# Silu through tanh: half * (tanh(half) + 1) inside an attention kernel

**Trace summary.** One profiled execution on the slowest core, in us unless ns is written; L12 is line 12 of the kernel. 1 busy time (PEld: TensorE's weight loads), 2 busy tenths in 40 slices (PEclk: granted clock), 3 DMA queues, 4 the chain that ended last, 5 costly groups with the idle time before them and its releaser, 6 DMA issues.

```text
span 672.5 us, 7871 instructions
## 1 busy us (share of the span) xinstructions
PE 573.2 (85%) x2938; PEld 276.2 (41%) x2938; DVE 439.0 (65%) x891; ACT 346.4 (52%) x408; POOL 66.7 (10%) x86
## 2 busy tenths in 40 slices
PE   3528789999999989999998988998989998866965
PEld 2214343333533444354334435553434434314664
DVE  5246855766599949768995866778767876313542
ACT  3112164546567656547666643754667454761430
POOL 2030050000000402000020400000620100001100
PEclk9769779999999979999998978999779999996887
DMA  6379930647100030303020000010002000000001
GB/s 183 78 194 216 272 105 0 144 116 165 33 24 26 1 74 1 74 0 74 22 53 24 2 24 1 1 57 0 25 1 79 10 2 0 2 0 1 0 1 63
DMA packets 18557, 36.14 MB, mean 54 GB/s; under 512 B 3956, under 2 KB 10476, under 8 KB 17496
## 3 DMA queue, kind: packets, MB, share of 16 engines
q1 hardware_dynamic: 18432, 35.62, 21.0%
q10 hardware_dynamic: 88, 0.02, 0.0%
HBM read 20.50 MB, written 14.70 MB: 52 GB/s over the span
## 4 chain that ended last, share of the span: by engine, by line
PE 61%; DVE 23%; ACT 5%; DMA 4%; issue 4%; SPq 3%; POOL 0%; POOLq 0%; DVEq 0%
PE bank L851 16%; PE bank L740 14%; DVE halfmax L972 14%; PE bank L719 9%; PE sT L719 4%; PE sT L832 4%; PE bank L792 3%; PE bank L761 2%; PE bank L754 2%; ACT prob L683 2%; DVE stats L903 2%; PE bank L749 1%; DVE xs L1016 1%; PE bank L813 1%; DMA qs<-stack_rows 1%
## 5 line engine op out<-in xcount | busy, mean ns | idle before, releaser
L972 DVE TENSOR_REDUCE halfmax<-bank 128x1 f32<-128x512 f32 x512 | 319.6, 684 | 88.2 <-PE bank L740 86.3
L683 ACT ACTIVATE prob<-sT 128x1024 f32<-128x1024 f32 x256 | 247.9, 1024 | 151.0 <-PE sT L832 150.2
L740 PE MATMUL bank<-ks,qs 50*128 50x512 f32 x512 | 196.1, 501 | 43.2 <-DVE halfmax L972 20.2
L740 PEld LDWEIGHTS bank<-ks,qs 50*128 50x128 f32 x512 | 79.6, 191 | 174.6 <-DVE halfmax L972 105.9
L851 PE MATMUL bank<-prob,vp 128*17 128x512 f32 x1024 | 140.0, 619 | 0.4 <-ACT prob L683 0.4
L832 PE MATMUL sT<-qs,ks 52*128 52x512 f32 x512 | 99.7, 424 | 14.1 <-ACT prob L683 9.6
L547 POOL TENSOR_TENSOR rstd<-var,neghalf 128x4 f32<-128x4 f32 x14 | 14.2, 1014 | 546.3 <-DVE var L913 546.3
L832 PEld LDWEIGHTS sT<-qs,ks 52*128 52x128 f32 x512 | 53.8, 193 | 31.1 <-ACT prob L683 19.5
L719 PE MATMUL bank<-w,hT 128*128 128x256 f32 x144 | 39.3, 409 | 0.0
L719 PEld LDWEIGHTS bank<-w,hT 128*128 128x128 f32 x144 | 27.0, 204 | 15.5 <-DVE halfmax L972 12.3
L851 PEld LDWEIGHTS bank<-prob,vp 128*17 128x17 f32 x1024 | 17.1, 96 | 34.6 <-issue 23.8
(11 more groups left out here) (131 smaller groups left out, 474.7 us busy)
## 6 DMA issues: line engine op xcount, KB each, us to landing
stack_rows<-late SPq DMA_DIRECT2D x16, 512.0 KB, 6.7
ks<-stack_rows SPq DMA_DIRECT2D x16, 384.0 KB
qs<-stack_rows SPq DMA_DIRECT2D x32, 192.0 KB, 3.4
stack_rows<-late SPq DMA_DIRECT2D x16, 256.0 KB, 5.7
out_x<-xs SPq DMA_DIRECT2D x4, 512.0 KB, 2.9
xs<-in_x SPq DMA_DIRECT2D x4, 256.0 KB, 3.9
xs<-in_x SPq DMA_DIRECT2D x2, 512.0 KB, 5.9
late<-in_L_cond_emb_w SPq DMA_DIRECT2D x1, 1024.0 KB, 8.7
```

The costliest lines, as they stand in the source:

```text
L683: act.activation(prob[:, c % 2, 2 * u:2 * u + 2, :].rearrange("p j n -> p (j n)"), sT[u][:, :], ACT.Exp).then_inc(exp_done, 1)
L740: last = pe.matmul(o, qs[rows, s % SLOTS, c, t * P:(t + 1) * P], ks[rows, hg, c, half * HALF:(half + 1) * HALF], start=True, stop=True)
L972: dve.tensor_reduce(halfmax[:, s % 2, r, half:half + 1], o, axis=AX.X, op=ALU.max, negate=True).then_inc(u.done, 1)
```

**Starting point.**

| | before |
|---|---|
| time, median of 3 runs | 676.3 us (672.86 to 678.95) |
| profiled execution, its own time | 674.29 us |
| its span | 672.5 us |
| TensorE busy (matmul) | 573.2 us (85%) |
| VectorE busy | 439.0 us (65%) |
| ScalarE busy | 346.4 us (52%) |
| GpSimd busy | 66.7 us (10%) |
| TensorE's mean granted clock | 0.924 of full speed |
| chain of work that ended last | TensorE 61%, VectorE 23%, ScalarE 5%, DMA 4% |

**Reference program.**

```python
# layer 0: 16 heads of 16 channels, softmax over all tokens
xn = layer_norm(x, norm_w, norm_b)
q, k = xn @ q_w + q_b, xn @ k_w + k_b
att = softmax(einsum('bnhl,bmhl->bnmh', q, k) + (1 - mask) * -1e6, axis=2)
y = einsum('bnmh,bmhl->bnhl', att, (xn @ v_w + v_b) * mask)
e = silu(emb) @ emb_w + emb_b
scale, shift = split(e)
h = layer_norm(y, sb_norm_w, sb_norm_b) * (1 + scale) + shift
x = x + silu(h) @ out_w + out_b
# layer 1: 8 heads of 32 channels, linear attention
q = softmax(q, over the channels of a head); k = softmax(k, over the tokens)
y = q @ (k^T v)
x = x + silu(_ln(y, ln2_w, ln2_b) * (1 + scale) + shift) @ W_out + b_out
```

**Patch.** Silu(u) is u * sigmoid(u), and with half = u / 2 this is half * (tanh(half) + 1). Inside the loop the modulation (`modA`, `modB`) exists a second time, halved, so that `hT` holds half of the Silu's argument. ScalarE writes tanh of it into the half of `z` that the transposes have read (`bend`), and VectorE makes (tanh + 1) * half in `hT`, one product of 128x1024 at each of the five places, queued at the end of the step after the tanh. The output projection goes one step later (`last + 2` for `last + 1`). The second layer's two Silus stand each behind its own transposes; before, both stood behind those of the second half. GpSimd and VectorE write the next layer norm into `z` only once the product is done. The conditioning vector takes tanh with scale 0.5 on ScalarE and a product of 128x8 on VectorE, and its missing factor 0.5 is in the copy of the embedding rows. The tail keeps Silu.

```diff
@@ -121,8 +121,8 @@
...
         emb = sb("emb", [P, 2, 2 * KC, B])
-        modA = sb("modA", [P, 2, KC, B])
-        modB = sb("modB", [P, 2, KC, B])
+        modA = sb("modA", [P, 2, 2, KC, B])
+        modB = sb("modB", [P, 2, 2, KC, B])
         kmax = sb("kmax", [P, B, KC])
@@ -154,6 +154,11 @@
...
+        def bend(h):
+            return z[:, h * QT:(h + 1) * QT, :].rearrange("p t d -> p (t d)").rearrange("p (k n) -> p k n", k=KC)
@@ -170,6 +175,7 @@
...
+        ctanh_ready, tanh_ready = sem("ctanh_ready"), sem("tanh_ready")
...
@@ -231,7 +237,7 @@
...
             last = layer_norm("mid0", 0, h, NT * HG * (h + 1) + 2)
-            last = layer_end("out0", 0, h, last + 1)
+            last = layer_end("out0", 0, h, last + 2)
             last = layer_norm("in1", 0, h, last)
@@ -242,10 +248,10 @@
...
         last = layer_norm("mid1", 0, 1, last)
-        first = layer_end("out1", 0, 0, last + 1)
+        first = layer_end("out1", 0, 0, last + 2)
         first = layer_norm("mid0", 1, 0, max(first - 3, NT * HG * 3 + 2))
         last = layer_end("out1", 0, 1, last + 3)
-        first = layer_end("out0", 1, 0, first + 1)
+        first = layer_end("out0", 1, 0, first + 2)
         first = layer_norm("in1", 1, 0, first)
@@ -272,9 +278,9 @@
...
             dve_mid[k + 1].append(("aggr", kind, b, h))
-            if kind == "mid0" or (kind == "mid1" and h == 1):
-                for hh in ([h] if kind == "mid0" else range(NH)):
-                    act_at[begins["T", kind, b, h, 1]].append(("silu", kind, b, hh))
+            if kind[:3] == "mid":
+                act_at[begins["T", kind, b, h, KC - 1]].append(("silu", kind, b, h))
+                dve_at[begins["T", kind, b, h, KC - 1] + 1].append(("silu", kind, b, h))
@@ -284,6 +290,7 @@
...
         on_pool = LNS[NH:]
+        silus = [key[1:] for k in range(STEPS + 2) for key in act_at[k] if key[0] == "silu"]
         LNS += [("mid0", B - 1, 1), ("in1", B - 1, 1), ("mid1", B - 1, 0), ("mid1", B - 1, 1)]
@@ -553,8 +560,11 @@
...
                 pool.wait_ge(shift_ready, on_pool.index(key) + 1)
-                gone = unit[("T", *layer_before(key), KC - 1)]
+                former = layer_before(key)
+                gone = unit[("T", *former, KC - 1)]
                 pool.wait_ge(gone.ready, gone.ready_at)
+                if former in silus:
+                    pool.wait_ge(silu_ready[former], 1)
                 for i in range(QT):
@@ -592,13 +602,13 @@
...
-            def mod(kind, b, kc):
+            def mod(kind, b, kc, whole):
                 l = int(kind == "mid1")
...
                     return col("ln_w", kc), col("ln_b", kc)
-                return modA[:, l, kc, b:b + 1], modB[:, l, kc, b:b + 1]
+                return modA[:, whole, l, kc, b:b + 1], modB[:, whole, l, kc, b:b + 1]
@@ -606,8 +616,7 @@
...
                     act.wait_ge(last.done, last.done_at)
-                    there = hT[:, :, h * HALF:(h + 1) * HALF]
-                    act.activation(there, there, ACT.Silu).then_inc(silu_ready[key[1:]], 1)
+                    act.activation(bend(h), hT[:, :, h * HALF:(h + 1) * HALF], ACT.Tanh).then_inc(tanh_ready, 1)
                     return
@@ -623,7 +632,7 @@
...
                     name, bb, h, kc = key[1:]
-                    scale, bias = mod(name, bb, kc)
+                    scale, bias = mod(name, bb, kc, int(ending))
                     if name[:3] == "mid" and kc == 0:
@@ -641,7 +650,7 @@
...
                 elif kind == "emb":
-                    act.activation(erow[:, key[1], :], u.bank[0:B, :], ACT.Copy).then_inc(u.done, 1)
+                    act.activation(erow[:, key[1], :], u.bank[0:B, :], ACT.Copy, scale=0.5).then_inc(u.done, 1)
                 elif kind == "values":
@@ -671,7 +680,7 @@
...
             act.wait_ge(cols_ready, 2)
-            act.activation(scond[:, :, :], cols[:, COL["cond"]:COL["cond"] + B * EC], ACT.Silu).then_inc(scond_ready, 1)
+            act.activation(scond[:, :, :], cols[:, COL["cond"]:COL["cond"] + B * EC], ACT.Tanh, scale=0.5).then_inc(ctanh_ready, 1)
             for key in pro_rest:
@@ -920,8 +929,11 @@
...
                     dve.wait_ge(pow_ready, L - NH + 1)
-                    gone = unit[("T", *layer_before((kind, b, h)), KC - 1)]
+                    former = layer_before((kind, b, h))
+                    gone = unit[("T", *former, KC - 1)]
                     dve.wait_ge(gone.ready, gone.ready_at)
+                    if former in silus:
+                        dve.wait_ge(silu_ready[former], 1)
                 for i in range(QT):
@@ -933,10 +945,13 @@
...
                     for dst, name in ((modA, w), (modB, bias)):
-                        dve.scalar_tensor_tensor(out=dst[:, l], in0=emb[:, l, 0:KC, :], scalar=1.0, in1=by_col(name, KC), op0=ALU.add, op1=ALU.mult).then_inc(mod_step, 1)
+                        dve.scalar_tensor_tensor(out=dst[:, 1, l], in0=emb[:, l, 0:KC, :], scalar=1.0, in1=by_col(name, KC), op0=ALU.add, op1=ALU.mult).then_inc(mod_step, 1)
                 dve.wait_ge(mod_step, 4)
                 for l in range(2):
-                    dve.tensor_tensor(modB[:, l], modB[:, l], emb[:, l, KC:2 * KC, :], op=ALU.add).then_inc(mod_ready, 1)
+                    dve.tensor_tensor(modB[:, 1, l], modB[:, 1, l], emb[:, l, KC:2 * KC, :], op=ALU.add).then_inc(mod_step, 1)
+                dve.wait_ge(mod_step, 6)
+                for dst in (modA, modB):
+                    dve.tensor_scalar(dst[:, 0], dst[:, 1], 0.5, 0.0, op0=ALU.mult, op1=ALU.add).then_inc(mod_ready, 1)
@@ -949,6 +964,12 @@
...
                     return normalise(*key[1:])
+                if kind == "silu":
+                    h = key[3]
+                    half = hT[:, :, h * HALF:(h + 1) * HALF]
+                    dve.wait_ge(tanh_ready, silus.index(key[1:]) + 1)
+                    dve.scalar_tensor_tensor(out=half, in0=bend(h), scalar=1.0, in1=half, op0=ALU.add, op1=ALU.mult).then_inc(silu_ready[key[1:]], 1)
+                    return
                 if kind == "qsum":
@@ -1076,6 +1097,9 @@
...
                 aggregate("in0", 1, h)
+            dve.wait_ge(ctanh_ready, 1)
+            dve.scalar_tensor_tensor(out=scond[:, :, :], in0=scond[:, :, :], scalar=1.0, in1=cols[:, COL["cond"]:COL["cond"] + B * EC].rearrange("p (b e) -> p b e", b=B),
+                                     op0=ALU.add, op1=ALU.mult).then_inc(scond_ready, 1)
             for key in dve_beside:
```

**Predicted.** The prediction took TensorE to bound the attention loop, with ScalarE's work counting only where it delays exponentials. About 8 us gained from loads minus 3 us for products gave about 5 us: 671.5 us, between 664.5 and 678.

**After the run.** New time over old: 0.9838, so faster.

| | before | after |
|---|---|---|
| time, median | 675.28 us (672.86 to 678.95, 4 runs) | 664.41 us (663.26 to 665.55, 4 runs) |
| ratio, 95% interval | | 0.9838 (0.981 to 0.9865) |
| profiled execution, its own time; its span | 674.29 us; 672.5 us | 663.26 us; 661.5 us |
| VectorE busy | 439.0 us | 446.4 us |
| ScalarE busy | 346.4 us | 334.5 us |

The change takes off 10.9 us, 1.6%.

What follows compares the result with a forecast made beforehand.

Steps and rivals of the forecast that it cites:

- What bounds the loop, and that a Silu is a burst that holds back the exponentials: Attention loop: TensorE is short, its idle time mostly VectorE's maxima keeping banks; ScalarE, half idle, counts only where bursts delay exponentials.
- The loads, 8 us: Silu sites in the loop: removing eight table loads gains about 8 us, four sites at up to 2.3 us of TensorE waiting.
- The products, 3 us: VectorE in the loop: five added 128x1024 products take 6.5 us together, half charged because VectorE also idles, costing 3 us.
- The order, "only shifts work", nothing: Output projections in the loop: moving them one step later only shifts work, with no gain or cost counted.
- The start: Kernel start: the exponentials' load after the conditioning's Silu also goes, for a gain of nothing or 1 us.
- The way to the other side: Loop: all 6.5 us of products hold banks, later projections disturb bank order, stalls become waits for maxima; about 681 us.

**Why the prediction was too small.**

The kernel became 10.9 us faster (664.41 us for 675.28 us), where about 5 us had been predicted: 671.5 us, and 664.5 us at the least. The main cause of the gain is that the eight table loads are gone which the five Silus inside the loop brought: with Tanh in place of Silu and nothing else changed, the kernel took 662.96 us for 675.6 us, 12.6 us less. With copies of nearly a load's length in place of the loads it took 675.07 us. In the prediction three terms failed: the loads were sized too low, the products too low as well, which nearly cancels, and the later output projections were put at nothing, where they gave about 4 us.

- **What bounds the loop, and that a Silu is a burst that holds back the exponentials.** This was right. The score matmuls' idle time fell from 14.1 us to 5.7 us (7.9 us with Tanh alone), and the copies, which brought the time back, show that ScalarE's time at those places is what counts. Only one reading was loose: of the 43.2 us of idle time before the maxima's matmuls VectorE is named for 20.2 us, which is not most of it; 12.6 us ended on a DMA transfer. The Trainium skill, "ScalarE: Activation LUTs", section "Table sets: the hidden batching unit", puts exp and tanh in one set and advises to batch activations by set; the trace after agrees, with no load at the exponentials or the tanh.
- **The loads, 8 us. Mis-sized.** The prediction took four stalls of up to 2.3 us. The stalls themselves were sized rightly: with the trace before and that with Tanh alone laid side by side, the steps of the loop that hold the loads give 8.3 us. But the prediction said "hardly more", with the idle time of the score matmuls as the bound. Idle time was not all that a stall cost. Behind it TensorE's granted clock fell: the step behind the first Silu ran at 0.61 of full speed and took 7.0 us, and 4.5 us at 1.00 with Tanh alone. Together the loads were worth 12.6 us by the medians, 13.3 us by the ratio. The Trainium skill, "TensorE: Matmul & The Clock Gate", section "HAM oscillation — how this bites in real kernels", tells of matmuls that start at the lower clock behind each wait (for a DMA there); the granted clock here agrees behind three of the four places, with ScalarE as the one waited for; behind the fourth it stayed at 1.00.
- **The products, 3 us. Mis-sized.** They were taken as 6.5 us, half of it hidden in VectorE's idle time of 88.2 us before its maxima. They measured 1219 ns each, 6.1 us. But leaving them out of the changed kernel saved 7.2 us, and making them twice cost 10.9 us more. VectorE's idle time is an average over the loop; right where the products stand its maxima wait behind them, and TensorE for the maxima: at the first place the same 19 matmuls took 3.5 us with the product and 2.7 us without, both at the full clock. Only about 2.4 us of the 6.1 us went into idle time before the maxima. The other 3.7 us are about what the products added to the loop in the two traces (3.9 us); why the medians differ by 7.2 us is not shown. The lower clock is a likely part: with each product made twice, TensorE waited 1.65 us at the second place for 0.39 us, and its granted clock over the two steps was 0.72 for 1.00.
- **The order, "only shifts work", nothing. Wrong.** The output projections, and what follows them, one step later gave 3 to 4 us by themselves (672.49 us for 675.6 us, ratio 0.9938), and 4.5 us by the ratios in the changed kernel (670.05 us without the move).
- **The start.** At most 1 us was expected there, and the first exponential came 0.8 us earlier (85.7 us for 86.5 us). With Tanh alone, where the load at the start is kept, it came 1.0 us earlier, so the load cannot be credited with it.
- **The way to the other side.** It said that the products would fall on the path in full, the later projections disturb the order and the stalls only turn into waits for maxima, to give 681 us. The first came true in its size, 7.2 us. The second was the other way round. Of the third little came: the idle time of the score matmuls fell by 8.4 us, that of the maxima's matmuls rose by 2.2 us.

The sum in parts of the ratio: loads -0.0197, later projections -0.0062, products +0.0109, and -0.0012 (0.8 us) that is left for the second layer's Silus, each behind its own half, and the conditioning. Together they make -0.0162, 10.9 us. The first three terms have 95% intervals of 0.003 to 0.004 each way, so the rest is not told from nothing. In microseconds of some 676 these are 13.3, 4.2, -7.4 and 0.8. The predicted 8 - 3 was 5 us: 5.3 us too little for the loads and 4.4 us too little for the products, two errors that nearly cancel by luck, so that most of the 5.9 us by which the forecast missed has the size of the order's 4.2 us, which was not counted.

What stays open is where in the loop the later projections save their time. The traces of both orders have the same work in different steps, and the profiles of the move alone and of the changed kernel without it are each of the slowest execution. How the cost of the loads divides between waits and clock, 8.3 us and 4.0 us in the traces, rests on one execution each, that of Tanh alone the fastest of four; with copies in place of the loads nearly the same total came with smaller waits and more of the lower clock. Why the clock fell at three of the stalls and not behind the fourth is open too.

**What to carry to other kernels.**

A Silu inside the loop of exponentials brought two table loads, and Tanh none; so look in the trace which of ScalarE's functions bring loads. The time between the last exponential ahead of it and the next behind it is what TensorE may have to wait. Price such a stall as the idle time of TensorE and, on top, the steps behind it that run at the lower clock: look at the granted clock there, not at idle time alone. Moving work by one step of a full loop is not free of effect either: here it gave about 4 us, so it has to be measured by itself. Work moved to a second engine is not half free because that engine idles on the average; look at what stands right behind it in its queue and who waits for that.

**What the hardware showed that was not expected.**

- A wait of 2.31 us of TensorE in a loop that is otherwise nearly full was followed by a step at a mean of 0.61 of full speed, in which eight matmuls took 1.91 us that take 1.05 us at the full clock. With the loads gone and a wait of 0.28 us the same step ran at 1.00; copies on ScalarE of nearly the loads' length brought the fall back (0.60, behind a wait of 1.65 us), so it doesn't depend on what ScalarE does meanwhile.
- The table loads took 1283 ns of ScalarE's time and no more: at the first place the Silu began 0.02 us after its load had ended (236.19 us for 234.89 + 1.28), the next load at the end of the Silu, and the exponential again 0.02 us after that load. The Trainium skill, "ScalarE: Activation LUTs", section "What ACT_TABLE_LOAD costs", adds about 1380 ns for a drain to each switch; the measurement decides, and here no such time shows, with gaps of at most 0.02 us at all eight loads.
- 6.1 us of added VectorE work at five places of the loop moved the time by 7.2 us (657.18 us to 664.41 us), and the next 6.1 us by 10.9 us (to 675.28 us), though VectorE was idle for a third of the span.
